# Pairwise products as 64-row halves read from a bag-major feature tile, with whole-block PSUM copies and moves on two queues

## The chip, the cores and the metric

One core of one Trainium2 chip runs the kernel. The metric is device time in microseconds (us), the lower the better. The engines are PE (TensorE), DVE (VectorE), ACT (ScalarE), POOL (GpSimd) and SP (SyncE, which here issues transfers).

## What is computed

A recommendation model on 2048 bags (samples). A bottom MLP makes a vector x of 64 numbers for each bag, 26 tables give one pooled row of 64 numbers each, and the products of every pair among these 27 features go with x into a top MLP:

```python
x = relu(dense_x @ W_bot0 + b_bot0); x = relu(x @ W_bot1 + b_bot1); x = relu(x @ W_bot2 + b_bot2)
pooled = vmap(_emb_bag_sum)(emb_tables, sparse_idx, sparse_off)   # 26 x 2048 x 64
T = concatenate([x[:, None, :], transpose(pooled, (1, 0, 2))], axis=1)
Z = einsum('bik,bjk->bij', T, T)
li, lj = triu_indices(27, k=1)                                    # 351 pairs
z = concatenate([x, Z[:, li, lj]], axis=1)                        # 415 numbers a bag
y = relu(z @ W_top0 + b_top0)                                     # 512
y = relu(y @ W_top1 + b_top1)                                     # 256
return sigmoid((y @ W_top2 + b_top2)[:, 0])
```

All of it is float32. One float32 product on PE is two passes in the trace, each with its own weight load.

## The kernel before

**Table stage.** For each of the 26 tables POOL gathers 16 blocks of 128 rows by indirect transfers (416 of them, L352), DVE builds membership matrices (L470) and PE sums the rows into bags (L712), turns the result (L694), and ACT writes it to `featT` (`copy_turned`, L540). `featT` has the 64 numbers of a feature in partitions 0 to 63 for bags 0 to 1023 and in 64 to 127 for bags 1024 to 2047. The bottom MLP (L678, L682, L687) runs between the tables.

**Products stage.** The bags go in 8 chunks (`c`) of 2 x 128 bags, a chunk in 8 units (`u`) of 4 groups, a group being 4 bags of each half. Per unit and per chunk:

- DVE stages 8 groups at a time (`stage`, L232 to L240): `still` holds 4 bags of 32 feature columns, `moving` the same features of both halves side by side, each with zeros in the other half's partitions. `featT` is feature-major, so this is a transposing copy.
- PE makes one product a group (`gram_unit`, L255): 128 rows, 128 columns of `still`, 208 of `moving`.
- ACT copies three of the four bags' 32-partition squares from PSUM to `pairs`, DVE the fourth (`copy_unit`, L221). PSUM holds two units, so unit `u+2` waits for the copies of unit `u`.
- After the chunk's 8 units SP issues 20 transfers (`shuffle`, L304 and L307) that pack the useful products into `z`, six blocks of 128 rows for the top MLP. `z` and `pairs` have two slots, by the parity of the chunk.
- PE runs the 7 tiles of the top MLP of chunk `c-2` after the units 1 to 7 of chunk `c` (`top_tile`, L667): four with six products each (`wt0` by `z`), two with four, one with two. ACT takes each result (L585, L588, L592). The tiles of chunks 6 and 7 come after the last unit.

The order on every engine is that of the code. The loop over chunks is unrolled for chunks 0, 1, 6 and 7 and a hardware loop for the four between (`each_chunk`).

Of the kernel before, what the change touches and what calls it, by code (L numbers as in the profile page):

```python
# [49 lines left out]
MOVES = QUAD * (QUAD + 1)  # L50
GB = 2 * SUB * QUAD
# [6 lines left out]
def build(nc, off, idx, tables, xT, Wb0, bb0, Wb1, bb1, Wb2, bb2, Wt0, bt0, Wt1, bt1, Wt2, bt2, out):  # L58
    with ExitStack() as ctx:
# [38 lines left out]
        def parts(tile, *widths):  # L98
# [27 lines left out]
        wb0 = wb0[0:DENSE, :]  # L126

        late = featT[:, (FEA - 8) * HALF:]
        TN = T * NB
        PW = STEPS + LAG  # L130
        (thr_raw, thr_i, lo_i, hi_i, idx_raw, idx_base, passed, block_end, k_of_step, k_int, off0, thr) = parts(
            late, B, TN, TN, TN, TN, TN, (NB - 1) * PW, NB, 32, 32, 1, B + 1)
# [39 lines left out]
        zeros_ready = sem("zeros_ready")  # L172
        staged = sem("staged")
# [3 lines left out]
        shuffled = [sem("shuffled_a"), sem("shuffled_b")]  # L177
        x_placed = sem("x_placed")
# [47 lines left out]
        def bags_of(at, rows_of, first, end):  # L226
            return featT[rows_of, first * HALF:end * HALF].rearrange("p (f b) -> p b f", b=HALF)[
                :, bass.ds(at, GB)]

        def stage_still(copy, at, slot, first, end):  # L230

            copy(still[:, slot, :, first:end], bags_of(at, slice(0, P), first, end))  # L232
            if first == 0:
                copy(still[:, slot, :, FEA:], bags_of(at, slice(0, P), 0, PAD))

        def stage_moving(copy, at, slot, half, first, end):

            first = max(first, 1)
            rows_of = slice(D * half, D * half + D)
            return copy(moving[rows_of, slot, :, half, :, first - 1:end - 1],  # L240
                        bags_of(at, rows_of, first, end).rearrange("p (g b) f -> p g b f", b=QUAD))
# [557 lines left out]
```

## Time and profile before

| | |
|---|---|
| median of 3 runs | 778.75 us (778.14 to 779.82) |
| the profiled execution | 778.75 us |
| its span in the trace | 776.9 us |
| busy: PE, weight loads, DVE, ACT, POOL | 677.1, 603.3, 458.7, 227.4, 406.8 us |
| table stage, to the first product | 0 to 552.8 us |
| products stage | 552.8 to 776.9 us |

The span is what the trace shows, first to last instruction. 1.85 us of the execution's own time lie around it. A matmul's row begins where PE takes the instruction up and ends with its last result, so rows of neighbours overlap; what counts is the step from one start to the next.

### The profile page before, as it was taken

Reading aid. Unit: us, or ns where it says so; the run is one execution under the profiler, and the core shown is the slowest. Engines: PE = TensorE matmul, PEld = TensorE weight load, DVE = VectorE, ACT = ScalarE, POOL = GpSimd, SP = SyncE. Lnnn points to the kernel's source line nnn. Section 1 sums busy time; section 2 is a strip of 40 time slices with the busy share of each in tenths; the row PEclk is TensorE's granted clock in tenths of the full one; section 3 lists DMA queues with packets and bytes.
Section 4 is the critical chain, followed back from the end, with each engine's and each line's share of the span. In section 5 each row is a group of like instructions: output and inputs, shape, how many; then the busy total and the mean of one; then the engine's idle time right before and its main releaser. Section 6 shows DMA issues by size and latency. Waiting matters only on the chain.

```text
span 776.9 us, 15121 instructions
## 1 busy us (share of the span) xinstructions
PE 677.1 (87%) x4040; PEld 603.3 (78%) x4041; DVE 458.7 (59%) x1589; ACT 227.4 (29%) x434; POOL 406.8 (52%) x432
## 2 busy tenths in 40 slices
PE   0498778888889898989898989988889999999997
PEld 0487677777788787878777877867778889888976
DVE  7767666655664646566546565666895664556300
ACT  0011111111111112112212121211586766666531
POOL 6777777777777777777777777774000000000000
PEclk9997555555555858585858585755999999999999
DMA  5111111111111111111111111110011101110110
GB/s 156 27 27 26 26 25 25 27 25 27 26 27 27 27 27 25 27 26 27 26 26 26 27 25 25 27 26 14 29 32 41 28 19 27 36 24 20 29 36 0
DMA packets 39406, 22.77 MB, mean 29 GB/s; under 512 B 31377, under 2 KB 32545, under 8 KB 39214
## 3 DMA queue, kind: packets, MB, share of 16 engines
q0 software_dynamic: 13312, 13.66, 7.9%
q1 hardware_dynamic: 26068, 8.78, 4.8%
q8 instruction: 16, 0.26, 0.1%
q14 instruction: 10, 0.07, 0.0%
HBM read 16.88 MB, written 0.01 MB: 22 GB/s over the span
## 4 chain that ended last, share of the span: by engine, by line
PE 47%; POOL 28%; issue 14%; DVE 4%; DMA 3%; SPq 2%; ACT 1%; DVEq 1%; POOLq 0%; ACTq 0%
POOL loop L352 27%; PE ps L712 16%; PE ps L667 15%; PE ps L255 9%; DMA loop<-tables,idx_slot 3%; PE ps L678 2%; PE ps L682 2%; SPq L304 1%; PE ps L694 1%; DVE pairs L445 1%; DVE featT L402 1%; DVE featT L403 1%; DVE loop L470 0%; ACT pairs L221 0%; PE ps L640 0%
## 5 line engine op out<-in xcount | busy, mean ns | idle before, releaser
L352 POOL DMA_INDIRECT loop<-tables,idx_slot x416 | 401.3, 965 | 129.0 <-issue 122.5
L712 PEld LDWEIGHTS ps<-loop 128*128 128x128 f32 x1612 | 304.8, 285 | 64.5 <-issue 57.3
L712 PE MATMUL ps<-loop 128*128 (+1 forms) x1612 | 322.9, 376 | 30.0 <-DVE loop L470 16.2
L470 DVE TENSOR_SCALAR loop<-iota_l,bag_base,seg 128x128 f32<-128x128 bf16 x806 | 230.8, 372 | 112.7 <-issue 56.9
L221 ACT COPY pairs<-ps 32x208 f32<-32x208 f32 x192 | 98.0, 510 | 38.0 <-PE ps L255 35.9
L255 PE MATMUL ps<-moving,still 128*128 128x208 f32 x512 | 99.7, 342 | 7.1 <-DVE pairs L221 5.4
L255 PEld LDWEIGHTS ps<-moving,still 128*128 128x128 f32 x512 | 90.1, 190 | 14.5 <-DVE moving L240 5.8
L445 DVE TENSOR_SCALAR pairs<-iota_l,lo_slot 128x128 bf16<-128x128 bf16 x432 | 88.5, 302 | 4.6 <-DVE lo_slot L440 4.6
L667 PE MATMUL ps<-z,wt 128*128 128x256 f32 x384 | 87.3, 379 | 0.6 <-issue 0.6
L667 PEld LDWEIGHTS ps<-z,wt 128*128 128x128 f32 x384 | 72.5, 190 | 10.1 <-issue 1.5
L221 DVE COPY pairs<-ps 32x208 f32<-32x208 f32 x64 | 31.8, 516 | 67.2 <-PE ps L255 66.4
L540 ACT COPY featT<-ps 128x1024 f32 (+1 forms) x27 | 27.3, 1012 | 134.3 <-PE ps L694 134.3
L240 DVE COPY moving<-featT 64x832 f32 (+3 forms) x68 | 57.3, 842 | 0.5
L449 DVE TENSOR_SCALAR seg<-ps 128x16 f32<-128x16 f32 x27 | 4.7, 174 | 88.1 <-PE ps L642 88.1
L521 ACT COPY idx_slot<-idx_all 128x8 int32 (+1 forms) x56 | 10.8, 197 | 143.5 <-PE ps L712 141.3
L529 ACT ACTIVATE z<-ps,bias 128x256 f32<-128x256 f32 x32 | 15.1, 473 | 119.6 <-PE ps L678 119.6
L694 PE MATMUL ps<-ident,loop 128*128 128x128 f32 x216 | 44.4, 375 | 0.0
L682 PE MATMUL ps<-z 128*128 128x256 f32 x128 | 42.9, 494 | 0.0
L694 PEld LDWEIGHTS ps<-ident,loop 128*128 128x128 f32 x216 | 39.9, 213 | 0.4 <-issue 0.2
L678 PE MATMUL ps<-pairs,z 13*128 (+1 forms) x64 | 38.3, 700 | 0.0
L704 PE MATMUL ps<-zeros 128*128 128x64 bf16 x52 | 7.6, 238 | 33.8 <-issue 33.8
L682 PEld LDWEIGHTS ps<-z 128*128 128x128 f32 x128 | 31.3, 257 | 5.3
(71 smaller groups left out, 332.1 us busy)
## 6 DMA issues: line engine op xcount, KB each, us to landing
loop<-tables,idx_slot POOLq DMA_INDIRECT x416, 2.4
z<-pairs SPq DMA_DIRECT2D x96, 40.0 KB
wt<-Wt SPq DMA_DIRECT2D x1, 1536.0 KB
z<-pairs SPq DMA_DIRECT2D x32, 40.5 KB
z<-Wb SPq DMA_DIRECT2D x1, 512.0 KB
loop<-Wt SPq DMA_DIRECT2D x1, 512.0 KB, 3.9
z<-pairs SPq DMA_DIRECT2D x32, 7.5 KB
featT<-idx SPq DMA_DIRECT2D x1, 208.0 KB, 2.6
```

The source lines that it names most:

```text
L221: last = copy(dst[rows_of], banks[rows_of, :, :, bag * T:(bag + 1) * T])
L240: return copy(moving[rows_of, slot, :, half, :, first - 1:end - 1], bags_of(at, rows_of, first, end).rearrange("p (g b) f -> p g b f", b=Q ...
L255: last = pe.matmul(ps[:, at:at + 2 * P].rearrange("p (h j) -> p h j", h=2)[:, :, 0:QUAD * T], still[:, slot, QUAD * group:QUAD * (group + ...
L352: g.indirect_dma_start(rows[:, par, k * D:(k + 1) * D], None, table_rows, bass.IndirectOffsetOnAxis(ap=idx_slot[:, par, k:k + 1], axis=0), ...
L445: return v.tensor_scalar(ge_lo[:, c, :], iota_l[:, :], lo_slot[:, c:c + 1], None, ALU.is_ge)
L470: last = v.tensor_scalar(member[:, s % 16, :], iota_l[:, :], bag_base[:, bass.ds(ks[s] * -1 + s, 1)], seg[:, par, bass.ds(ks[s], 1)], ALU. ...
L540: a.copy(featT[:, bass.ds(t * HALF, HALF)], bank(ACC[par], 2)).then_inc(turned_read, 1)
L667: last = mm(dst, weights, columns, start=(k == 0), stop=(k == len(pairs) - 1))
L678: mm(dst, wb0[:, i * P:(i + 1) * P], x_sb[:, bass.ds(half * HALF + c * CH, CH)], start=True, stop=True).then_inc(mlp_made, 1)
L682: last = mm(dst, wb1[:, k, (i - 4) * P:(i - 3) * P], hid0[:, k, :], start=(k == 0), stop=(k == H0 // P - 1))
L694: last = nc.tensor.transpose(bank(ACC[par], 2)[:, j * P:(j + 1) * P], pooled[:, j * P:(j + 1) * P], ident[:, :])
L712: mm(ps[:, bass.ds(ks[s] * -D + (s * D + acc * BANK), D)], member[:, s % 16, :], rows[:, par, bass.ds(ks[s] * D, D)], start=False, stop=(s ...
```

## The change

- `featT` becomes bag-major: the 27 features of a bag lie side by side (`feats`), which `copy_turned` and the last tile of the bottom MLP now write with a step of 27 numbers. `still`, `moving`, `stage` and the two zero fills of POOL go.
- A group is two products, one for each half: 64 rows, 108 columns of weights (4 bags of 27), 104 moving columns read from `featT` in place. Each half has a PSUM bank of its own.
- A unit's result is 108 partitions by 416 columns for each half; ACT copies the whole of half 0, DVE the whole of half 1. `pairs` is four times as wide.
- `z` and `wt0` have four blocks in place of six (`PARTS`; two of 122 rows, two of 128), so a top tile of the first layer has four products.
- 28 smaller transfers a chunk in place of 20: 21 on SP, the 7 of the fourth bag on POOL. ACT places x with four copies of 32 partitions in place of two of 64.
- PE's loop over chunks is unrolled; that of ACT and DVE stays.

```diff
+NZ = 4
+PARTS = ((1, 4, 0, 8), (5, 4, 8, 8), (9, 4, 16, 16), (13, 4, 32, 16), (17, 4, 48, 24), (21, 4, 72, 24), (25, 2, 96, 26))
+X_AT = 96
+K_OF = (122, 122, P, P)
...
+POOL_BAGS = 1
+SP_MOVES = (QUAD - POOL_BAGS) * len(PARTS)
+POOL_MOVES = POOL_BAGS * len(PARTS)
...
         hid1 = sb("hid1", [P, H1 // P, CH])
 
 
-        still = sb("still", [P, 2, GB, FPAD])
-        moving = sb("moving", [P, 2, GB // QUAD, 2, QUAD, T])
...
-        def copy_unit(eng, copy, cs, done, c, slot, u):
-
-            unit, par = UNITS * c + u, u % 2
-            eng.wait_ge(gram_made, unit + 5)
-
-            banks = ps[:, (4 + 2 * par) * BANK:(6 + 2 * par) * BANK].rearrange("p (g h j) -> p h g j", h=2, g=SUB)
-            dst = pairs[:, slot, :, :, u * SUB:(u + 1) * SUB].rearrange("p j h g -> p h g j")
-            for bag in cs:
-                rows_of = slice(FPAD * bag, FPAD * bag + FPAD)
-                last = copy(dst[rows_of], banks[rows_of, :, :, bag * T:(bag + 1) * T])
-            last.then_inc(done, 1)
-
-
-
-        def bags_of(at, rows_of, first, end):
...
+        def copy_unit(eng, copy, half, done, c, slot, u):
+
+            eng.wait_ge(gram_made, UNITS * c + (u + 1))
+            at = (4 + 2 * (u % 2) + half) * BANK
+            copy(pairs[0:QUAD * FEA, slot, :, half, u * SUB:(u + 1) * SUB].rearrange("p j g -> p g j"),
+                 ps[0:QUAD * FEA, at:at + SUB * QUAD * T].rearrange("p (g j) -> p g j", g=SUB)).then_inc(done, 1)
+
+        def chunk_moved(eng, slot, twice):
+
+            eng.wait_ge(shuffled[slot], 8 * SP_MOVES * twice)
+            eng.wait_ge(pool_moved[slot], 8 * POOL_MOVES * twice)
+
+        def move(queue, done, slot, bag):
+
+            for f, n, at, r in PARTS:
+                j = bag * T + f - 1
+                queue.dma_start(z[at:at + r, slot, 0:n, bag].rearrange("p n h q -> p n (h q)"),
+                                pairs[FEA * bag:FEA * bag + r, slot, j:j + n].rearrange("p n h q -> p n (h q)")
+                                ).then_inc(done, 16)
...
-            if u % 2 == 0:
-                pe.wait_ge(staged, UNITS // 2 * c + (u // 2 + 1))
-            pe.wait_ge(gram_act, unit + 1)
-            pe.wait_ge(gram_dve, unit + 1)
-            slot = u // 2 % 2
+            if unit >= 2:
+                pe.wait_ge(gram_act, unit - 1)
+                pe.wait_ge(gram_dve, unit - 1)
             for g in range(SUB):
-                group = SUB * (u % 2) + g
-                at = (4 + 2 * (u % 2)) * BANK + 2 * P * g
-                last = pe.matmul(ps[:, at:at + 2 * P].rearrange("p (h j) -> p h j", h=2)[:, :, 0:QUAD * T],
-                                 still[:, slot, QUAD * group:QUAD * (group + 1)].rearrange("p b f -> p (b f)"),
-                                 moving[:, slot, group].rearrange("p h b f -> p h (b f)"), start=True, stop=True)
+                first = HCH * c + QUAD * (SUB * u + g)
+                for half in range(2):
+                    rows_of = slice(D * half, D * half + D)
+                    bags = feats[rows_of, first:first + QUAD]
+                    at = (4 + 2 * (u % 2) + half) * BANK + QUAD * T * g
+                    last = pe.matmul(ps[0:QUAD * FEA, at:at + QUAD * T],
+                                     featT[rows_of, first * FEA:(first + QUAD) * FEA], bags[:, :, 1:], start=True, stop=True)
             last.then_inc(gram_made, 1)
...
-                sp.wait_ge(gram_act, UNITS * (c + 1) + 2)
-                sp.wait_ge(gram_dve, UNITS * (c + 1) + 2)
+                sp.wait_ge(gram_act, UNITS * (c + 1))
+                sp.wait_ge(gram_dve, UNITS * (c + 1))
                 if c >= 2:
                     sp.wait_ge(top_made, 7 * c - 3)
-                else:
-                    sp.wait_ge(zeros_ready, 2)
-                for bag in range(QUAD):
-                    at = FPAD * bag
-                    for m in range(QUAD):
-                        r, n = (FEA, NJ) if m == 0 else (FPAD, NJ - 1)
-                        sp.dma_start(z[FPAD * m:FPAD * m + r, slot, 0:n, bag].rearrange("p n h q -> p n (h q)"),
-                                     pairs[at:at + r, slot, PAD + m:PAD + m + QUAD * (n - 1) + 1:QUAD].rearrange(
-                                         "p n h q -> p n (h q)")).then_inc(shuffled[slot], 16)
-                    sp.dma_start(z[FEA:FPAD, slot, :, bag].rearrange("p n h q -> p n (h q)"),
-                                 pairs[at + FEA:at + FPAD, slot, 0:NJ].rearrange(
-                                     "p n h q -> p n (h q)")).then_inc(shuffled[slot], 16)
+                for bag in range(QUAD - POOL_BAGS):
+                    move(sp, shuffled[slot], slot, bag)
...
-            g.memset(moving[0:D, :, :, 1], 0.0).then_inc(pool_step, 1)
-            g.memset(moving[D:P, :, :, 0], 0.0).then_inc(pool_step, 1)
-            pool.wait_ge(pool_step, 3)
-            pool.sem_inc(zeros_ready, 1)
-            pool.wait_ge(mlp_read, 7 * NCH + 1)
-            g.memset(z[32:D, :, NJ - 1].rearrange("p s b h q -> p s (b h q)"), 0.0).then_inc(zeros_ready, 1)
+            for c in range(NCH):
+                pool.wait_ge(gram_act, UNITS * (c + 1))
+                pool.wait_ge(gram_dve, UNITS * (c + 1))
+                if c >= 2:
+                    pool.wait_ge(top_made, 7 * c - 3)
+                for bag in range(QUAD - POOL_BAGS, QUAD):
+                    move(g, pool_moved[c % 2], c % 2, bag)
...
-            def stage(at, slot, first=0, end=FEA):
-
-                stage_still(v.tensor_copy, at, slot, first, end)
-                for half in range(2):
-                    last = stage_moving(v.tensor_copy, at, slot, half, first, end)
-                if end == FEA:
-                    last.then_inc(staged, 1)
-
-
-            dve.wait_ge(turned_read, T + 1)
-            for batch in range(2):
-                stage(GB * batch, batch, 0, T)
-            dve.wait_ge(turned_read, T + 2)
-            for batch in range(2):
-                stage(GB * batch, batch, T)
-
             def chunk(c, slot, first, last):
                 if not first:
-                    dve.wait_ge(shuffled[slot], 8 * MOVES * (c - slot))
+                    chunk_moved(dve, slot, c - slot)
                 for u in range(UNITS):
-                    if u % 2 == 0 and not (first and slot == 0 and u == 0) and not (last and u == UNITS - 2):
-                        dve.wait_ge(gram_made, UNITS * c + u + 4)
-                        stage(HCH * c + GB * (u // 2 + 1), (u // 2 + 1) % 2)
-                    copy_unit(dve, v.tensor_copy, (3,), gram_dve, c, slot, u)
+                    copy_unit(dve, v.tensor_copy, 1, gram_dve, c, slot, u)
 
...
-                    a.activation(featT[D * half:D * half + D, bass.ds(c * CH, CH)], src[0:D, :],
-                                 ACT.Relu, bias=bias[0:D, cb2:cb2 + 1]).then_inc(mlp_read, 1)
+                    a.activation(feats[D * half:D * half + D, bass.ds(c * CH, CH), 0], src[0:D, :], ACT.Relu,
+                                 bias=bias[0:D, cb2:cb2 + 1]).then_inc(mlp_read, 1)
...
-                a.copy(featT[:, bass.ds(t * HALF, HALF)], bank(ACC[par], 2)).then_inc(turned_read, 1)
+                a.copy(feats[:, :, bass.ds(t, 1)], bank(ACC[par], 2).rearrange("p (b f) -> p b f", f=1)).then_inc(turned_read, 1)
...
-                    copy_unit(act, a.copy, (0, 1, 2), gram_act, c, slot, u)
+                    copy_unit(act, a.copy, 0, gram_act, c, slot, u)
                     if u and not first:
                         top_tile(c - 2, slot, u - 1)
                 for half in range(2):
-                    x = a.copy(z[D:P, slot, NJ - 1, :, half, :],
-                               featT[D * half:D * half + D, bass.ds(c * HCH, HCH)].rearrange("p (q b) -> p b q", b=QUAD))
+                    for part in range(2):
+                        d0 = D * half + 32 * part
+                        x = a.copy(z[X_AT:P, slot, NZ - 2 + part, :, half, :],
+                                   feats[d0:d0 + 32, bass.ds(c * HCH, HCH), 0].rearrange("p (q b) -> p b q", b=QUAD))
                 x.then_inc(x_placed, 1)
...
-                    pairs = [(wt0[:, n, i * P:(i + 1) * P], zc[:, n]) for n in range(NJ)]
+                    pairs = [(wt0[0:k, n, i * P:(i + 1) * P], zc[0:k, n]) for n, k in enumerate(K_OF)]
...
-            pe.wait_ge(zeros_ready, 1)
+            pe.wait_ge(turned_read, T + 2)
             pe.wait_ge(mlp_read, 7 * NCH + 1)
 
 
@@ -744,9 +700,9 @@
                         top_tile(c - 2, slot, u - 1)
                 if first and slot:
                     pe.wait_ge(top_in, 16)
-                    pe.wait_ge(zeros_ready, 2)
-
-            each_chunk(pe, chunk)
+
+            for c in range(NCH):
+                chunk(c, c % 2, c < 2, c == NCH - 1)
```

On PE, chunk 2 (the first with top tiles) before, from its unit 1; `ps<-moving,still` is a product, `ps<-z,wt` a top tile:

```order
L652 REGISTER_ALU [waits x_placed]
L655 ISA [waits shuffled_a]
L667 MATMUL ps<-z,wt 128x256 [waits top_read]
L667 MATMUL ps<-z,wt 128x256 x5
L248 REGISTER_ALU
L249 REGISTER_ALU [waits staged]
L255 MATMUL ps<-moving,still 128x2x104 [waits gram_dve,gram_act]
L255 MATMUL ps<-moving,still 128x2x104 x3
L655 REGISTER_ALU
```

and the same place in the changed program, from the first top tile:

```order
L623 MATMUL ps<-z,wt 128x256 [waits pool_moved_a,top_read,shuffled_a,x_placed]
L623 MATMUL ps<-z,wt 128x256 x3
L242 MATMUL ps<-featT 108x104 [waits gram_dve,gram_act]
L242 MATMUL ps<-featT 108x104 x7
L623 MATMUL ps<-z,wt 128x256 [waits top_read]
L623 MATMUL ps<-z,wt 128x256 x3
L242 MATMUL ps<-featT 108x104 [waits gram_dve,gram_act]
L242 MATMUL ps<-featT 108x104 x7
```

The 4 products of a unit have become 8 smaller ones, a top tile has 4 products for 6, and the register work of the loop is gone. On SP, the first transfers of chunk 0 before:

```order
L304 DMA z<-pairs 27x6x64 [waits zeros_ready,gram_dve,gram_act]
L304 DMA z<-pairs 32x5x64 x3
L307 DMA z<-pairs 5x6x64
L304 DMA z<-pairs 27x6x64
L304 DMA z<-pairs 32x5x64 x3
```

and now:

```order
L225 DMA z<-pairs 8x4x64 [waits gram_dve,gram_act]
L225 DMA z<-pairs 8x4x64
L225 DMA z<-pairs 16x4x64 x2
L225 DMA z<-pairs 24x4x64 x2
L225 DMA z<-pairs 26x2x64
```

The transfers are of 8 to 26 partitions and wait for the copies alone. On POOL, where nothing stood after the gathers but three fills, every chunk now has this (here chunk 2):

```order
L225 DMA z<-pairs 8x4x64 [waits top_made,gram_dve,gram_act]
L225 DMA z<-pairs 8x4x64
L225 DMA z<-pairs 16x4x64 x2
L225 DMA z<-pairs 24x4x64 x2
L225 DMA z<-pairs 26x2x64
```

These are the seven moves of the fourth bag, beside SP's 21.

## Rows read from the trace of the kernel before

**Rows 1.** The page, parts 1 and 2: span and granted clock in 40 slices
```profile
span 776.9 us, 15121 instructions
...
PEclk9997555555555858585858585755999999999999
```

**Rows 2.** Stretches of the products stage: start and end, length, busy times, clock, DMA
```profile
552.00:585.00 33.00, 27.23 (x143) 24.65 (x144) 27.75 (x49) 26.03 (x52) 0.49 (x1) 1.00 0.15 38
585.00:741.00 156.00, 155.33 (x781) 139.31 (x780) 89.10 (x140) 102.90 (x199) 0.00 (x0) 1.00 0.13 27
741.00:777.00 36.00, 30.30 (x136) 24.10 (x134) 0.00 (x0) 8.90 (x18) 0.00 (x0) 1.00 0.09 20
```

**Rows 3.** The page, part 5: costliest groups, two rows
```profile
L352 POOL DMA_INDIRECT loop<-tables,idx_slot x416 | 401.3, 965 | 129.0 <-issue 122.5
...
L540 ACT COPY featT<-ps 128x1024 f32 (+1 forms) x27 | 27.3, 1012 | 134.3 <-PE ps L694 134.3
```

**Rows 4.** Groups by form, 552 to 742 us
```profile
L255 PE MATMUL ps<-moving,still 128*128 128x208 f32 x512 | 99.7, 342 | 7.1 <-DVE pairs L221 5.4 <-POOL z L363 1.4 <-issue 0.3
L221 ACT COPY pairs<-ps 32x208 f32<-32x208 f32 x192 | 98.0, 510 | 38.0 <-PE ps L255 35.9
L255 PEld LDWEIGHTS ps<-moving,still 128*128 128x128 f32 x512 | 90.1, 190 | 14.5 <-DVE moving L240 5.8 <-issue 2.7 <-ACT pairs L221 2.3
...
L221 DVE COPY pairs<-ps 32x208 f32<-32x208 f32 x64 | 31.8, 516 | 67.2 <-PE ps L255 66.4
L240 DVE COPY moving<-featT 64x832 f32 x32 | 28.1, 878 | 0.2
```

**Rows 5.** Timeline of PE in a middle chunk: start, length (us), instructions
```profile
641.22 1.57 PE L255 MATMUL ps<-moving,still 128*128 128x208 f32 x8
642.62 2.75 PE L667 MATMUL ps<-z,wt 128*128 128x256 f32 x12
645.22 0.34 PE L255 MATMUL ps<-moving,still 128*128 128x208 f32 x1
```

**Rows 6.** Timeline around the start of the products stage
```profile
541.57 3.68 PE L712 MATMUL ps<-loop 128*128 x32
...
551.39 0.47 ACT L534 ACTIVATE featT<-ps,bias 64x256 f32<-64x256 f32 x1
...
552.76 3.05 PE L255 MATMUL ps<-moving,still 128*128 128x208 f32 x16 [1.44 <-POOL z L363]
...
585.05 1.28 ACT L221 ACT_TABLE_LOAD   x1 [0.74 <-DMA z<-pairs]
```

**Rows 7.** Timeline of PE at two places of the table stage
```profile
300.37 0.55 PE L640 MATMUL ps<-lt_hi,ones 128*128 128x16 bf16 x16
...
353.82 0.50 PE L712 MATMUL ps<-loop 128*128 x3
354.25 0.69 PE L678 MATMUL ps<-pairs,z 13*128 x2
354.88 0.55 PE L712 MATMUL ps<-loop 128*128 x3
```

**Rows 8.** Timeline of SP's queue: one early load, then moves of chunks
```profile
3.46 1.57 SPq L282 DMA_DIRECT2D bias<-bb  x3
...
715.08 2.81 SPq L304 DMA_DIRECT2D z<-pairs  x4
...
741.30 2.81 SPq L304 DMA_DIRECT2D z<-pairs  x4
744.15 0.81 SPq L307 DMA_DIRECT2D z<-pairs  x1
...
755.55 0.81 SPq L307 DMA_DIRECT2D z<-pairs  x1
```

**Rows 9.** Timeline of PE in the last 20 us
```profile
756.06 1.02 PE L667 MATMUL ps<-loop,wt 128*1 128x256 f32 x4 [0.56 <-ACT loop L588]
...
757.66 10.60 PE L667 MATMUL ps<-z,wt 128*128 128x256 f32 x48 [0.57 <-issue]
```

More of the change, by code:

```diff
@@ L49 @@
 RUN = HCH // QUAD
-MOVES = QUAD * (QUAD + 1)
-GB = 2 * SUB * QUAD
+POOL_BAGS = 1
+SP_MOVES = (QUAD - POOL_BAGS) * len(PARTS)
+POOL_MOVES = POOL_BAGS * len(PARTS)
 BANK = 512
@@ L67, in build @@
         featT = sb("featT", [P, FEA * HALF])
-        wt0 = sb("wt0", [P, NJ, Y0])
-        z = sb("z", [P, 2, NJ, QUAD, 2, RUN])
-        pairs = sb("pairs", [P, 2 * T * 2 * RUN])
+        wt0 = sb("wt0", [P, NZ, Y0])
+        z = sb("z", [P, 2, NZ, QUAD, 2, RUN])
+        pairs = sb("pairs", [P, 2 * QUAD * T * 2 * RUN])
         hid1 = sb("hid1", [P, H1 // P, CH])
-        still = sb("still", [P, 2, GB, FPAD])
-        moving = sb("moving", [P, 2, GB // QUAD, 2, QUAD, T])
         NR = NB * D
@@ L114, in build @@
         wt1 = wt1.rearrange("p (k n) -> p k n", n=Y1)
-        x_sb, ge_lo = parts(pairs, B, NB * P // 2)
+        feats = featT[:, :].rearrange("p (b f) -> p b f", f=FEA)
+        TN = T * NB
+        PW = STEPS + LAG
+        (x_sb, ge_lo, wb0, wb1, wb2, hid0,
+         thr_raw, thr_i, lo_i, hi_i, idx_raw, idx_base, passed, block_end, k_of_step, k_int, off0, thr) = parts(
+            pairs, B, NB * P // 2, H0, H0 // P * H1, H1 // P * D, H0 // P * CH,
+            B, TN, TN, TN, TN, TN, (NB - 1) * PW, NB, 32, 32, 1, B + 1)
         x_sb = x_sb[0:DENSE, :]
         ge_lo = ge_lo.bitcast(BF16).rearrange("p (c l) -> p c l", l=P)
-        pairs = pairs[:, :].rearrange("p (s j h q) -> p s j h q", s=2, j=T, h=2)
-        early = z[:, :, :, :, :, :].rearrange("p s n b h q -> p (s n b h q)")
-        wb0, wb1, wb2, hid0 = parts(early, H0, H0 // P * H1, H1 // P * D, H0 // P * CH)
+        wb0 = wb0[0:DENSE, :]
         wb1 = wb1.rearrange("p (k n) -> p k n", n=H1)
@@ L125, in build @@
         hid0 = hid0.rearrange("p (m c) -> p m c", c=CH)
[L126 to L132, printed above, removed]
+        pairs = pairs[:, :].rearrange("p (s j h q) -> p s j h q", s=2, j=QUAD * T, h=2)
         thr_raw, thr_i, lo_i, hi_i, idx_raw, idx_base, k_int = (
@@ L171, in build @@
         mlp_read = sem("mlp_read")
-        zeros_ready = sem("zeros_ready")
-        staged = sem("staged")
         gram_made = sem("gram_made")
@@ L177, in build @@
         shuffled = [sem("shuffled_a"), sem("shuffled_b")]
+        pool_moved = [sem("pool_moved_a"), sem("pool_moved_b")]
         x_placed = sem("x_placed")
@@ L226, in bags_of @@
-        def bags_of(at, rows_of, first, end):
[L227 to L241, printed above, removed]
+        def copy_unit(eng, copy, half, done, c, slot, u):
[3 more added lines that the diff above has]
+                 ps[0:QUAD * FEA, at:at + SUB * QUAD * T].rearrange("p (g j) -> p g j", g=SUB)).then_inc(done, 1)
@@ L597, in chunk @@
                 if not first:
-                    act.wait_ge(shuffled[slot], 8 * MOVES * (c - slot))
+                    chunk_moved(act, slot, c - slot)
                 for u in range(UNITS):
-                    copy_unit(act, a.copy, (0, 1, 2), gram_act, c, slot, u)
+                    copy_unit(act, a.copy, 0, gram_act, c, slot, u)
                     if u and not first:
@@ L620, in _ @@
             pe.sem_inc(mlp_read, 1)
-            pe.sem_inc(gram_made, 4)
-            pe.sem_inc(gram_act, 2)
-            pe.sem_inc(gram_dve, 2)
             pe.sem_inc(top_made, 7)
@@ L651, in top_tile @@
                     pe.wait_ge(x_placed, c + 1)
-                    pe.wait_ge(shuffled[slot], 8 * MOVES * (c + (2 - slot)))
+                    chunk_moved(pe, slot, c + (2 - slot))
                 if i < 4:
@@ L768 @@
     w0 = np.asarray(L0_rec_W_top0)
-    wt0 = np.zeros((P, NJ, Y0), w0.dtype)
+    wt0 = np.zeros((P, NZ, Y0), w0.dtype)
     row = D
@@ L774 @@
         for j in range(i + 1, FEA):
-            n, m = divmod(j - 1 - PAD, QUAD)
-            at = (32 * m + i, n) if j > PAD else (FEA + i, j - 1)
-            wt0[at] = w0[row]
+            f, _, at, r = [part for part in PARTS if part[0] <= j][-1]
+            wt0[at + i, j - f] = w0[row]
             row += 1
-    wt0[D:P, NJ - 1] = w0[0:D]
+    wt0[X_AT:P, NZ - 2], wt0[X_AT:P, NZ - 1] = w0[0:D // 2], w0[D // 2:D]
     data = {
```

3 lines of the change are left out of this document (removed).

## The prediction, made before the changed kernel ran

> **What bounds the kernel now.** I read the clock line, then the stretches, the groups, and the timelines of PE and SP. The table stage is paced by POOL: 416 gathers at 965 ns with some 0.3 us of issue between them [rows 3], about 520 us, and the change touches neither the gathers nor what feeds them. `copy_turned` writes with a step now, at 1.01 us [rows 3], but it has idle time ahead of it at each table; only the last one is on the path, and I charge 0 (at most 1 us, if it doubled). So all is decided from 552 us on. There PE is busy 155.3 of 156.0 us in the six middle chunks, at the full clock [rows 2], while DVE has 89 and ACT 103: the stage is PE's. Chunks follow each other at 741.30 - 715.08 = 26.2 us [rows 8]. PE's rows give the same: 8 passes of products in 642.62 - 641.22 = 1.40 us, 12 passes of a top tile in 2.60 [rows 5]. So 0.175 us for 208 columns and 0.217 for 256, or 0.85 ns a column; per chunk 8 x 1.40 + 4 x 2.60 + 2 x 8 x 0.217 + 4 x 0.217 = 26.0.
>
> **Top tiles.** 4 products for 6: 8 passes, 1.73 us each. A chunk's top part goes from 14.8 to 11.3 us, 3.5 us saved. Nothing hides this, it is PE's own time.
>
> **Products.** Per unit 16 passes of 104 columns, 0.088 us each by the rate above. The weights of a pass are 108 columns. Where the moving side has only 64 columns, the weight loads set the pace: 32 passes in 3.68 us [rows 6], less one tail, are 0.110 us for 128 columns, so 0.093 for 108. One behind the other the 16 passes take 1.49 us, 0.09 more than today. If the two halves run side by side, which have separate partitions, separate weights and separate banks, it is 0.75. Those are the two ends. No row shows two halves at once. A row that bears on it: 16 small products with full weights go in 0.55 us including a tail of 0.17 [rows 7], 25 ns each, so taking instructions up is no limit. The halves alternate every two passes, and nothing in the rows but the array itself could tie them together; I take 0.75, with little more than even odds against 1.49. The Trainium skill (TensorE: Matmul & The Clock Gate, "The mechanism") says that matmuls in different row groups overlap, starting some 4 ns apart; by that the unit is the 0.75. The same section says that a weight load overlaps a running matmul only if their row groups differ. Here the trace disagrees: loads of 190 ns in the same rows as the running product [rows 4] leave a pace of 0.175. By the rule each half would take 4 x 2 x (0.093 + 0.088) = 1.45 us a unit, side by side with the other, and the time would be that of the first rival.
>
> **A price that the diff does not show.** Products now use 64 rows of the array and top tiles 128, and PE changes between them 7 times a chunk and back. The nearest rows are the 13-row products of the bottom MLP [rows 7]: the 64-column product before stops streaming at 353.82 + 0.50 - 0.17 = 354.15; the two 256-column passes end at 354.25 + 0.69 - 0.17 = 354.77 and so began at 354.34; the three passes behind end streaming at 355.26 and began at 354.98. So 0.19 us into the small form and 0.21 out of it, against nothing between products and top tiles today. 7 x 0.40 = 2.8 us a chunk.
>
> Chunk on PE: 8 x 0.75 + 11.3 + 2.8 = **20.1 us** (26.1 if one behind the other).
>
> **Copies.** ACT does one copy of 416 elements for three of 208 at 510 ns, DVE one for one at 516 [rows 4]. By ACT's 1012 ns for 1024 elements [rows 3] against 510, more elements cost 0.6 ns each: 0.64 us; doubled it would be 1.02. I take 0.9 for both. With 7 results of the top MLP and four small copies of x, ACT has some 13 us a chunk and DVE 7: hidden below 20. DVE's staging (0.88 us for each `moving` copy [rows 4]) goes; it was hidden in the middle chunks, but not in chunks 0 and 1.
>
> **Moves.** SP needs 20 issues from 741.30 to 756.36, and PE starts on what they brought at 757.66 [rows 8, 9]: 0.75 us each and 1.2 us to land. The 32-partition ones take 2.81 / 4 = 0.70. I take that for the new ones: 21 x 0.70 + 1.2 = 15.9 us (the loads at the start, 1.57 us for three, would make 12.2; at 0.85 it is 19.1). Below the chunk's 20.1, so hidden in the middle. It shows twice: between chunk 0 and 2, since chunk 2 reuses the slot of chunk 0, and at the end. POOL's 7, at the 1.25 us of a gather, take 8.8 and are hidden behind SP's 21.
>
> **The sum**, in the trace's time. The last write of x ends at 551.86 and the first product starts at 552.76, after a fill by POOL [rows 6]; without it 552.0. Chunk 0: 8 units, each bound by a copy and its hand-over, 1.0, and the last copy: 560.5. Its moves: 576.4 (585.05 now [rows 6]). PE idles some 7 us before that, and if its clock falls to the half level for a few us then, as it does in the table stage [rows 1], 2.5 us are lost. Chunks 2 to 7: 576.4 + 2.5 + 6 x 20.1 = 699.5. Last copy and moves: + 0.9 + 15.9 = 716.3. Top tiles of chunk 7 to the end: 776.9 - 757.7 = 19.2 today [rows 1, 9], less 3.5 = 15.7: 732.0. With the 1.85 us around the span **734 us**. The profiled execution before, 778.75, is also the median. Its own range, from the ends of the moves' price, of the clock's dip and the copies': 722 to 745.
>
> **Rivals.**
> 1. *The halves run one behind the other*, the array or the weight path taking one at a time. For it: every row shows one product at a time and one load ahead at most. Chunk 26.1. Chunk 0 ends at 565.3, moves 581.2, + 6 x 26.1 = 737.8, + 0.9 + 15.9 + 15.7 + 1.85 = **772**. Only the start, the last top tiles and the end gain.
> 2. *The moves become the pace*: SP's issues at 1.0 us with queueing behind POOL's, or POOL's at 3 us. For it, nothing in the rows except that 30 elements take 0.81 us to issue and 160 take 0.70 [rows 8], so size doesn't shorten them. At 1.0 a chunk's moves are 21.7 with the answer's issue, in SP's order: 560.5 + 8 x 21.7 + 15.7 + 1.85 = **752**.
> 3. *Slower: PE's clock.* In the table stage, with 64 columns behind each weight load, PE is mostly granted the half level, 1.2 GHz [rows 1], although it is busy; in the products stage today it is full all along [rows 2]. Products on half the rows could bring the half level into this stage. A chunk would be 2 x (6.0 + 11.3) + about 4 = 38.6 us and the kernel end near **860**. Without gain it is from a chunk of 27.2 us on (581.2 + 6 x 27.2 + 34.4 = 778.8), that is from 38% of a chunk at the half level, or at the full clock from 0.102 us a pass. Against it: today's units with PE idle a fifth of the time (chunks 0 and 1, 27.2 of 33.0 us busy [rows 2]) kept the full clock, and the top tiles between stay as wide.
>
> **Chances.** Forecast 0.47, rival 1 0.33, rival 2 and a part overlap of the halves together 0.08, rival 3 or another slow product 0.09, a draw 0.03. The range 722 to 777 takes in the first three. Faster by over 0.2% (what a measurement of this kernel can tell from no change) 0.88, within it 0.03, slower 0.09.
>
> **What would show it.** Right: starts of the two halves' passes a few ns apart, 16 passes in about 0.75 us; a gap of 0.2 us at each change of form; SP's first issues of a chunk 20 us apart; PE idle 6 to 8 us ahead of chunk 2; the full clock in the middle. Wrong: 1.5 us a unit (rival 1); PE waiting for moves in the middle chunks (2); a clock of half (3). The forecast hangs on the two halves above all, 37 us between its ends, then on the issue time of the moves: 0.25 us more an issue is 5 us more at each of the two places where it shows.

## The result, and the profile after

The changed kernel takes 738.52 us (median of 4 runs, 736.89 to 741.16) against 778.44 for the kernel before: a ratio of 0.9502, 95% interval 0.9448 to 0.9555. The forecast was 734, so the median is 4.5 us above it. The profiled execution is the longest of the four, 741.16 us, with a span of 739.3; the comparison with the sum is made against that span, where the forecast was 732.0. The last turned table is copied from 550.32 us on in this profile and from 550.35 on in the one before, so the whole difference of the two spans, 776.9 - 739.3 = 37.6 us, lies behind the table stage.

The page, parts 1 and 2, against [rows 1]:

```profile
span 739.3 us, 15598 instructions
...
PEclk9975655555555756758585756658589899999998
```

The products stage in stretches cut where the granted clock changes (start and end, length, busy times with counts, clock, DMA), against [rows 2]:

```profile
554.60:558.00 3.40, 3.40 (x42) 3.37 (x40) 2.31 (x3) 2.31 (x3) 0.00 (x0) 0.51 0.34 120
558.00:578.40 20.40, 13.26 (x232) 11.96 (x230) 11.18 (x14) 14.39 (x22) 7.96 (x14) 1.00 0.13 26
578.40:585.30 6.90, 3.88 (x10) 2.73 (x12) 1.58 (x2) 2.96 (x4) 0.00 (x0) 0.51 0.10 20
585.30:721.80 136.50, 127.40 (x1093) 99.01 (x1093) 39.46 (x46) 77.63 (x122) 23.52 (x42) 1.00 0.11 23
721.80:725.20 3.40, 3.40 (x8) 2.77 (x9) 0.00 (x0) 0.00 (x0) 0.00 (x0) 0.50 0.00 1
```

Through the long fourth stretch the clock is full and PE is busy 127.4 of 136.5 us, where before it had hardly a gap. Of the 9.1 us in which it idles, 3.5 are three waits for ACT at chunk boundaries, 4.45 the wait for the last moves, and 1.1 two waits for ACT between the last tiles; all are read below. Three short stretches are at the half level: in chunk 0, around the wait for the first moves, and in the first passes of the last top tiles. PE had idled 2.15, 7.31 and 4.45 us ahead of them. At the full clock the three would save half of PE's busy time in them, 1.7 + 1.9 + 1.7 = 5.3 us at most.

Groups of instructions from 553 to 722 us, different shapes apart (count | busy, mean ns | idle before, releaser), against [rows 4]:

```profile
L242 PE MATMUL ps<-featT 64*108 64x104 f32 x1024 | 63.0, 268 | 8.5 <-ACT pairs L213 5.3 <-ACT featT L491 2.1 <-DVE pairs L213 0.7
L242 PEld LDWEIGHTS ps<-featT 64*108 64x108 f32 x1024 | 54.7, 176 | 24.8 <-issue 13.2 <-ACT pairs L213 8.8 <-ACT featT L497 2.6
L213 DVE COPY pairs<-ps 108x416 f32<-108x416 f32 x64 | 54.6, 871 | 103.4 <-PE ps L242 94.7 <-DMA z<-pairs 8.6
L213 ACT COPY pairs<-ps 108x416 f32<-108x416 f32 x64 | 54.3, 874 | 19.3 <-PE ps L242 19.1
...
L225 POOL DMA_DIRECT2D z<-pairs x56 | 31.5, 570 | 141.3 <-PE ps L623 107.8 <-ACT pairs L213 28.1 <-DVE pairs L213 5.2
```

and from the page's costliest groups, against [rows 3]:

```profile
L328 POOL DMA_INDIRECT loop<-tables,idx_slot x416 | 404.3, 972 | 129.0 <-issue 121.6
...
L497 ACT COPY featT<-ps 128x1024 f32 (+1 forms) x27 | 59.2, 2193 | 134.2 <-PE ps L650 134.2
```

A whole-block copy takes 0.87 us on either engine, a move issued by POOL 0.57, and the strided `copy_turned` 2.19 us, where the dense one took 1.01. The gathers are as they were.

The start of the stage (start, length, instructions, idle before and its releaser), against [rows 6]:

```profile
550.32 2.19 ACT L497 COPY featT<-ps 128x1024 f32<-128x1024 f32 x1 [0.40 <-PE ps L650]
552.53 0.76 ACT L491 ACTIVATE featT<-ps,bias 64x256 f32<-64x256 f32 x1
...
553.44 5.88 PE L242 MATMUL ps<-featT 64*108 64x104 f32 x80 [2.15 <-ACT featT L491]
...
563.54 32.91 SPq L225 DMA_DIRECT2D z<-pairs  x42
...
581.42 3.75 PE L623 MATMUL ps<-z,wt 122*128 122x256 f32 x8 [7.31 <-issue]
```

A middle chunk, PE alone and then the other engines at the boundary to the next chunk, against [rows 5]:

```profile
641.65 1.01 PE L242 MATMUL ps<-featT 64*108 64x104 f32 x16
642.58 1.02 PE L623 MATMUL ps<-loop,wt 128*1 128x256 f32 x4
643.54 1.77 PE L242 MATMUL ps<-featT 64*108 64x104 f32 x32
...
643.71 1.28 ACT L549 ACT_TABLE_LOAD   x1 [0.15 <-PE ps L623]
...
645.01 0.72 ACT L549 ACTIVATE loop<-ps,bias 1x256 f32<-1x256 f32 x1
...
645.24 2.00 PE L623 MATMUL ps<-z,wt 122*128 122x256 f32 x8
645.75 1.72 ACT L563 COPY z<-featT 32x128 f32 x4
647.49 1.57 ACT L213 COPY pairs<-ps 108x416 f32<-108x416 f32 x2
...
648.40 1.01 PE L242 MATMUL ps<-featT 64*108 64x104 f32 x16 [1.17 <-ACT pairs L213]
```

Two readings. First, a unit: a run of 32 passes is 0.76 us longer than one of 16 (1.77 - 1.01), so that is what 16 passes take. The single records show how (start in us, from 641.82 on; by the program's order they alternate between the two halves):

```
641.823 MATMUL    641.829 MATMUL
641.918 MATMUL    641.924 MATMUL
642.013 MATMUL    642.019 MATMUL
```

A pass of either half starts every 95 ns, and the other half's 6 ns behind it. Second, the boundary: after the last unit ACT has a table load, the sigmoid of the answer and the four copies of x, 3.7 us in a row, before it can take the next chunk's first products out of PSUM. PE has run two units and one top tile ahead and waits 1.17 us for it. A row like this stands at three boundaries (606.23, 627.33 and 648.40), each with a table load close ahead (at 627.33 it stands behind the copies of x); at the ends of chunks 5 and 6, behind the loop, ACT has no table load and PE no wait.

SP's queue, against [rows 8]:

```profile
622.53 16.75 SPq L225 DMA_DIRECT2D z<-pairs  x21
...
643.63 16.45 SPq L225 DMA_DIRECT2D z<-pairs  x21
...
664.70 16.21 SPq L225 DMA_DIRECT2D z<-pairs  x21
...
684.54 16.21 SPq L225 DMA_DIRECT2D z<-pairs  x21
...
704.38 16.21 SPq L225 DMA_DIRECT2D z<-pairs  x21
```

A chunk's moves begin when its copies end, so these starts are the chunk's pace: 643.63 - 622.53 and 664.70 - 643.63 are 21.1 us in the loop, 684.54 - 664.70 and 704.38 - 684.54 are 19.84 outside it. The moves take 0.77 to 0.80 us each to issue.

PE at the end, against [rows 9]:

```profile
721.79 8.84 PE L623 MATMUL ps<-z,wt 122*128 122x256 f32 x32 [4.45 <-issue]
```

PE waits 4.45 us for the last moves, and the 32 passes behind take 8.84 us, 1.7 of it the half clock. The rest to the end is 739.3 - 721.79 = 17.5 us.

### The profile page after: what moved, and what is told of

Its sections match the earlier page's. It is cut to its first block, busy times and chain, and to the rows that moved or that the text cites. A ratio compares the mean times of both kernels' runs of the same rounds, so it can differ in the third digit from the quotient of the medians.

```text
span 739.3 us, 15598 instructions
## 1 busy us (share of the span) xinstructions
PE 629.8 (85%) x4424; PEld 545.8 (74%) x4425; DVE 388.8 (53%) x1455; ACT 224.8 (30%) x322; POOL 437.8 (59%) x485
## 3 DMA queue, kind: packets, MB, share of 16 engines
q0 software_dynamic: 15104, 14.56, 10.2%
## 4 chain that ended last, share of the span: by engine, by line
PE 64%; POOL 12%; issue 10%; DVE 5%; DVEq 4%; ACT 3%; DMA 2%; ACTq 0%; POOLq 0%
PE ps L668 28%; PE ps L623 13%; POOL loop L328 12%; PE ps L242 6%; PE ps L638 6%; PE ps L634 4%; PE ps L650 3%; DVEq L187 3%; DMA loop<-tables,idx_slot 2%; DVE loop L446 1%; PE ps L598 1%; PE ps L596 1%; PE ps L643 1%; ACT pairs L213 1%; DVE pairs L421 1%
## 5 line engine op out<-in xcount | busy, mean ns | idle before, releaser
L213 DVE COPY pairs<-ps 108x416 f32<-108x416 f32 x64 | 54.6, 871 | 103.4 <-PE ps L242 94.7
L497 ACT COPY featT<-ps 128x1024 f32 (+1 forms) x27 | 59.2, 2193 | 134.2 <-PE ps L650 134.2
L623 PE MATMUL ps<-z,wt 122*128 122x256 f32 (+1 forms) x256 | 65.7, 405 | 11.8 <-issue 11.8
L242 PEld LDWEIGHTS ps<-featT 64*108 64x108 f32 x1024 | 54.7, 176 | 24.8 <-issue 13.2
L242 PE MATMUL ps<-featT 64*108 64x104 f32 x1024 | 63.0, 268 | 8.5 <-ACT pairs L213 5.3
L623 PEld LDWEIGHTS ps<-z,wt 122*128 122x128 f32 (+1 forms) x256 | 48.7, 199 | 21.4 <-issue 12.8
L213 ACT COPY pairs<-ps 108x416 f32<-108x416 f32 x64 | 54.3, 874 | 19.3 <-PE ps L242 19.1
L638 PE MATMUL ps<-pairs 128*128 128x256 f32 x128 | 44.5, 509 | 0.0
L634 PE MATMUL ps<-pairs 13*128 (+1 forms) x64 | 38.4, 701 | 0.0
L638 PEld LDWEIGHTS ps<-pairs 128*128 128x128 f32 x128 | 32.1, 263 | 5.5
```

The costliest lines, as they stand in the source:

```text
L213: copy(pairs[0:QUAD * FEA, slot, :, half, u * SUB:(u + 1) * SUB].rearrange("p j g -> p g j"), ps[0:QUAD * FEA, at:at + SUB * QUAD * T].rea ...
L242: last = pe.matmul(ps[0:QUAD * FEA, at:at + QUAD * T], featT[rows_of, first * FEA:(first + QUAD) * FEA], bags[:, :, 1:], start=True, stop= ...
L497: a.copy(feats[:, :, bass.ds(t, 1)], bank(ACC[par], 2).rearrange("p (b f) -> p b f", f=1)).then_inc(turned_read, 1)
L623: last = mm(dst, weights, columns, start=(k == 0), stop=(k == len(pairs) - 1))
L634: mm(dst, wb0[:, i * P:(i + 1) * P], x_sb[:, bass.ds(half * HALF + c * CH, CH)], start=True, stop=True).then_inc(mlp_made, 1)
L638: last = mm(dst, wb1[:, k, (i - 4) * P:(i - 3) * P], hid0[:, k, :], start=(k == 0), stop=(k == H0 // P - 1))
```

## Experiments

My theory: the halves run side by side as long as their passes alternate closely; a chunk is PE's time, and the moves and copies show only at the start and at the end, and at one boundary a chunk. The rivals were that the order of the halves doesn't matter, that SP's queue sets the pace, and that the change of form costs nothing, so that the top tiles alone explain the gain. The ratios below are against the kernel before on the same chip.

One thing has to be known for reading the differences. The last turned table is copied from 546.40 to 550.35 us on in the profiles of this study, though no experiment changes anything ahead of it, so a difference of medians holds some us that the edit did not make. Free of it is the stretch from the start of that copy to the end of the span, in us:

| kernel | stretch | against the changed one |
|---|---|---|
| before | 226.6 | +37.6 |
| changed | 189.0 | |
| `e1_halves_in_turn` | 209.3 | +20.3 |
| `e8_two_groups_in_turn` | 194.4 | +5.4 |
| `e2_all_on_sp` | 212.5 | +23.5 |
| `e3_two_on_pool` | 176.3 | -12.7 |
| `e4_six_products` | 208.8 | +19.8 |
| `e5_tiles_in_pairs` | 178.8 | -10.2 |
| `e6_x_on_dve` | 185.7 | -3.2 |
| `e7_all_together` | 164.9 | -24.0 |

**The halves one after the other** (`e1_halves_in_turn`): in `gram_unit` the loop over the halves goes outside.

```diff
-            for g in range(SUB):
-                first = HCH * c + QUAD * (SUB * u + g)
-                for half in range(2):
+            for half in range(2):
+                for g in range(SUB):
+                    first = HCH * c + QUAD * (SUB * u + g)
```

> The changed kernel, but a unit's four products of half 0 all come ahead of the four of half 1, where they alternated. Theory: the overlap of the halves needs neighbours in different rows of the array; now only the border between the halves has that, so 16 passes take about 1.45 us for 0.76 at 0.095 us a pass. Chunks 2 to 7 gain 8 x 0.7 us each, 33 us, chunks 0 and 1 about 3 more between them: 773 to 777 us, a chunk of 25.9 us for 20.3. Rival: a product of 64 rows is quicker in itself, whatever stands beside it: no change, 738 us.

Measured 759.13 us, 0.9755 [0.9717, 0.9793]: 20.6 us of the gain are lost by the order alone, with the same instructions. It is less than the 773 to 777 that I expected. Timeline of PE:

```profile
641.92 1.47 PE L242 MATMUL ps<-featT 64*108 64x104 f32 x16
643.32 1.99 PE L623 MATMUL ps<-loop 128*128 128x256 f32 x8
```

A unit is 0.46 us longer, not 0.74. The single records say why: half 1's first pass starts at 642.391, together with half 0's fifth (642.385), so four of each half's eight passes still run in pairs. Where a half is alone (642.100, 642.195, 642.290), its passes start every 95 ns too. So the gain comes from the pairing, not from products of 64 rows being quicker in themselves, and where the halves pair up they go at twice the rate. The reading that fits is that PE works some four passes ahead, no further.

**Two groups of each half in turn** (`e8_two_groups_in_turn`): the same, but with blocks of four passes.

```diff
-            for g in range(SUB):
+            for pair, half, one in ((p, h, o) for p in range(2) for h in range(2) for o in range(2)):
+                g = 2 * pair + one
...
-                for half in range(2):
+                if True:
```

> The changed kernel, but two groups of half 0 (four passes), then two of half 1, and so on. With all four groups in turn (eight passes) the second half's loads began when the first half had four passes to go. Theory of a look-ahead of some four passes: blocks of four overlap almost fully, 0.75 to 0.85 us a unit, 738 to 743 us. Rival, the halves overlap only next to the border however far PE looks: blocks of four give 1.1 to 1.2 us a unit, 755 to 760 us.

743.41 us, 0.9551 [0.9520, 0.9581]. Timeline of PE:

```profile
640.71 1.09 PE L243 MATMUL ps<-featT 64*108 64x104 f32 x16
```

The row is 0.08 us longer than the 1.01 of the changed kernel, so 16 passes take 0.83 us against 0.75. So blocks of four are nearly within the look-ahead and blocks of eight are not, which fits the reading of the first run.

**All moves on SP** (`e2_all_on_sp`):

```diff
-POOL_BAGS = 1
+POOL_BAGS = 0
```

> The changed kernel, but all 28 moves of a chunk are issued by SP, none by POOL. Theory of the issue rate: 0.78 us each, so 21.9 us a chunk and 0.65 for the answer, more than PE's 20.3: SP becomes the pace, chunks come 22.5 us apart, and the two places where moves are exposed cost 5.5 us more each. 563.5 + 8 x 21.9 + 6 x 0.65 + 1.2 + 17.5 + 1.85 = 763 us. Rival: the issue is not what counts, the transfers are, and they are the same: 738 to 740 us. Between them, if SP's queue runs ahead enough to hide it in the middle: 749 us.

763.82 us, 0.9815 [0.9769, 0.9860]. SP's queue:

```profile
628.24 21.62 SPq L225 DMA_DIRECT2D z<-pairs  x28
649.90 0.65 SPq L290 DMA_DIRECT2D out<-loop  x1
650.66 23.08 SPq L225 DMA_DIRECT2D z<-pairs  x28
```

It has no gap left, and a chunk is 22.4 us (650.66 - 628.24) or more: 28 issues of 0.77 to 0.82 and the answer's. The second queue is worth some 24 us here. My second rival, the moves as the pace, would have been right with one queue.

**Two bags' moves on POOL** (`e3_two_on_pool`):

```diff
-POOL_BAGS = 1
+POOL_BAGS = 2
```

> The changed kernel, but POOL moves two of the four bags, so each queue issues 14 moves a chunk. Theory of the issue rate: SP 14 x 0.78 = 11.0 us, POOL 14 x 0.57 = 8.0, landed after 12.2 us for 17.4 to 17.9. Chunk 2 starts 5.5 us earlier with a shorter dip of the clock ahead of it, the last top tiles start right behind those of chunk 6 (4.3 us earlier) at the full clock (1.7 us more). The middle stays at 20.3. 726 to 728 us. Rival: the moves are bound by the transfers or by POOL's own work behind its issues: 735 to 740 us.

725.45 us, 0.9316 [0.9284, 0.9348], 13 us below the changed kernel. Timeline of SP's queue:

```profile
674.90 10.79 SPq L225 DMA_DIRECT2D z<-pairs  x14
...
694.74 10.79 SPq L225 DMA_DIRECT2D z<-pairs  x14
```

and of PE:

```profile
573.32 1.97 PE L623 MATMUL ps<-z,wt 122*128 122x256 f32 x8 [2.39 <-issue]
...
707.63 7.19 PE L623 MATMUL ps<-z,wt 122*128 122x256 f32 x32
```

The pace of the middle chunks is the same, 694.74 - 674.90 = 19.84. The gain is at the two places where moves show. From SP's first issue to the first top tile it is 573.32 - 560.36 = 13.0 us, where it was 17.9; at the end PE waits for nothing, 707.63 - 694.74 = 12.9 for 17.4. And both groups of tiles now run at the full clock (1.97 for 3.75, 7.19 for 8.84); PE idles 2.39 us before the first, where it idled 7.31, and not at all before the second. 4.9 + 4.5 + 1.8 + 1.65 = 12.9 is the whole gain. The two queues don't hold each other up: 14 issues take 0.77 us each on SP and, by POOL's rows, 0.56 on POOL.

**Six products to a top tile again** (`e4_six_products`):

```diff
-                    pairs = [... for n, k in enumerate(K_OF)]
+                    pairs = [... for n, k in list(enumerate(K_OF)) + [(2, P), (3, P)]]
```

> The changed kernel with the last two products of each first-layer top tile made twice, so six products as before the change (the outputs count those two blocks double). Theory: PE sets the middle, so each chunk costs 4 x 4 x 0.217 = 3.47 us more; in chunk 6 it hides behind the moves of chunk 7. 7 x 3.47 = 24 us: 762 to 763 us, a chunk of 23.8 us. Rival: the moves set the middle chunks already (17.4 us of 20.3 and their waits), and part of it is hidden: 745 to 755 us.

759.39 us, 0.9733 [0.9691, 0.9776], where I expected 762 to 763. Timeline of PE at a chunk boundary:

```profile
608.07 1.01 PE L242 MATMUL ps<-featT 64*108 64x104 f32 x16 [0.31 <-ACT pairs L213]
```

A chunk written out takes 23.3 us, 3.47 more, as 16 passes of 0.217 should. In the loop it is only 2.6 more (23.68): the one top tile that PE has between its lead and the unit that waits is now 0.87 us longer (4 x 0.217), and the wait shrinks from 1.17 to 0.31. So PE's wait there ends with ACT, at a fixed time. That hides 2.6 us at the three boundaries. And in front of the last top tiles PE now idles 1.0 us for 4.45 and they run at the full clock, which gives back 1.7: the two are why the time is below what I expected.

**Top tiles in pairs** (`e5_tiles_in_pairs`), on PE and ACT alike:

```diff
-                    if u and not first:
-                        top_tile(c - 2, slot, u - 1)
+                    if u % 2 and not first:
+                        for i in range(u - 1, min(u + 1, 7)):
+                            top_tile(c - 2, slot, i)
```

> The changed kernel, but the seven top tiles of a chunk come two at a time, behind units 1, 3, 5 and 7 (PE and ACT), so PE changes its form 4 times a chunk and back for 7. Theory of the price of 0.39 us a round trip: 1.2 us a chunk less. And since two units and two tiles now stand between the end of a chunk and the first product that waits for ACT, the 1.2 us that PE waits there in chunks 2 to 5 goes too. 6 x 1.2 + 4 x 1.2 = 12 us: 726 us. Rival, the boundary wait alone was the loss and the changes of form cost nothing: 734 us. Rival, two products stages in a row wait for the copies instead: 738 us or more.

728.61 us, 0.9348 [0.9313, 0.9383]. Timeline of PE:

```profile
643.21 1.77 PE L242 MATMUL ps<-featT 64*108 64x104 f32 x32
644.91 3.73 PE L624 MATMUL ps<-z,wt 122*128 122x256 f32 x16
```

PE changes form four times a chunk and back instead of seven. A chunk is 18.71 us everywhere: 19.84 less 3 x 0.38, and in the loop the wait of 1.2 us is gone too, since two top tiles, 3.5 us, now stand between PE's lead of two units and the unit that waits for ACT. That is 6 chunks x 1.13 = 6.8 us and three waits of 1.2, together 10.4; measured are 9.9. I had expected 12, with four waits in place of three.

**The copies of x on DVE** (`e6_x_on_dve`): the four copies move from the end of ACT's chunk to the end of DVE's, behind a wait for the top tiles that read the slot.

```diff
+                if not first:
+                    dve.wait_ge(top_made, 7 * c - 3)
...
-                        x = a.copy(z[X_AT:P, slot, NZ - 2 + part, :, half, :], ...
+                        x = v.tensor_copy(z[X_AT:P, slot, NZ - 2 + part, :, half, :], ...
```

> The changed kernel, but the four copies of x at a chunk's end (1.72 us) are made by DVE, which waits there for the top tiles that read the slot. Theory: PE's 1.17 us wait at the boundary of chunks 2 to 5 comes from ACT, which has the table load, the sigmoid and these copies between two copies of products; without the 1.72 it is gone. 4 x 1.2 = 5 us: 734 us, the loop's chunks at 19.9 to 20.0 for 21.1. Rival: the wait hangs on the sigmoid and its table load, or on the loop's own branch: 737 to 739 us.

735.55 us, 0.9446 [0.9413, 0.9479]. This interval overlaps that of the changed kernel (0.9448 to 0.9555), so the times alone don't show a gain; the profile does. Timeline:

```profile
639.86 1.28 ACT L557 ACT_TABLE_LOAD   x1 [0.15 <-PE ps L625]
...
641.16 0.72 ACT L557 ACTIVATE loop<-ps,bias 1x256 f32<-1x256 f32 x1
...
641.68 1.64 ACT L213 COPY pairs<-ps 108x416 f32<-108x416 f32 x2
...
643.31 0.84 PEld L242 LDWEIGHTS ps<-featT 64*108 64x108 f32 x16 [0.33 <-ACT pairs L213]
643.31 1.01 PE L242 MATMUL ps<-featT 64*108 64x104 f32 x16
```

The table load is still there, but the copies out of PSUM follow the sigmoid directly, and the gap on the row of PE's weight loads (0.33) is that of every change of form. All middle chunks take 19.84, and the stretch from the last turned copy on is 3.2 us shorter, about the three waits (3.6). So it is the sum of load, sigmoid and copies that made ACT late: taking away the copies, as here, or the load, as behind the loop, is enough.

**All together** (`e7_all_together`): two bags on POOL, tiles in pairs, and the last turned table copied half by ACT and half by DVE, since there it is on the path. The first two edits are those above; the third:

```diff
-            copy_turned(1, T)
+            act.wait_ge(turned, T + 1)
+            a.copy(feats[:, 0:BANK, T:FEA], ...).then_inc(turned_read, 1)
...
+            dve.wait_ge(turned, T + 1)
+            v.tensor_copy(feats[:, BANK:HALF, T:FEA], ...).then_inc(last_read, 1)
```

> The changed kernel with three edits: two bags moved by POOL (14 and 14 moves, 725.5 us alone), top tiles in pairs, and the last turned table copied half by ACT and half by DVE, where ACT's 2.19 us stood on the path. If each gives what it gives alone, 13 + 12 + 1.1 us: 712 us. If moves or copies become the wait in the shorter chunks (19 us), 715 to 722 us.

712.42 us, 0.9144 [0.9113, 0.9176], the fastest version: 26 us below the changed kernel, 66 below the one before. Timeline:

```profile
546.76 1.18 ACT L541 COPY featT<-ps 128x512 f32<-128x512 f32 x1 [0.40 <-PE ps L657]
546.76 1.17 DVE L464 COPY featT<-ps 128x512 f32<-128x512 f32 x1 [4.09 <-PE ps L657]
...
548.87 1.77 PE L243 MATMUL ps<-featT 64*108 64x104 f32 x32 [1.13 <-ACT featT L496]
...
557.84 42.83 SPq L226 DMA_DIRECT2D z<-pairs  x42
...
570.64 5.38 PE L630 MATMUL ps<-z,wt 122*128 122x256 f32 x16 [2.25 <-issue]
```

The two halves of the copy take 1.18 us together for 2.19, PE waits 2.25 us for chunk 0's moves where it waited 7.31, and chunks follow at 18.71. The products start 4.6 us earlier than in the changed kernel's profile; only 1.0 of that is the copy. The rest is the table stage, whose last copy starts at 546.76 in this profile and at 550.32 in that of the changed kernel. So the time came out as expected partly by luck: from that copy on the gain is 24.0 us, where I had added up 26.

The clock shows two things here. Chunk 0, behind a wait of PE of 1.13 us in place of 2.15, stays at 1.00 and takes 557.84 - 548.87 = 9.0 us for 10.1, so the dip there cost 1.1 us. And the first top tiles fall to the half level again: 16 passes take 5.38 us, where at the full clock they take 3.73 (`e5_tiles_in_pairs`, at 644.91). PE had idled 2.25 us before them, but in `e3_two_on_pool` 2.39 us, and there the clock stayed full. So the idle time just before doesn't tell by itself whether the clock falls; what decides it stays open.

## Why the prediction held, step by step, and where it missed

By terms, against the profiled span. Each row is the predicted and the measured time between the same two events (the first is a point in time), and the differences add up to 739.3 - 732.0.

| stretch | predicted | measured | difference |
|---|---|---|---|
| to the first product | 552.0 | 553.44 | +1.4 |
| chunk 0, to its copies' end | 8.5 | 10.1 | +1.6 |
| its moves, landed | 15.9 | 17.9 | +2.0 |
| clock dip and chunks 2 to 7, last copy | 124.0 | 122.96 | -1.0 |
| last moves, landed | 15.9 | 17.4 | +1.5 |
| last top tiles to the end | 15.7 | 17.5 | +1.8 |

- **Halves side by side: right**, 0.75 us a unit. This was the choice on which 37 us hung, and the first experiment shows that it is not free: it needs passes that alternate. The Trainium skill (TensorE: Matmul & The Clock Gate, "The mechanism") has tiles in different rows start some 4 ns apart; the trace agrees in kind, with 6 ns. The pace of each half, 95 ns for a 108-column weight and a 104-column pass, is the 0.093 that I had scaled from the rows of the 64-column products. The same page ("Step-by-step: what each phase is for") lets PE pull a weight load ahead also where it goes to a second buffer; these rows agree with that and not with the stricter rule that the prediction weighed, since loads of 172 ns in the rows of a running pass leave a pace of 95. The buffer itself no row shows.
- **Change of form: right**, predicted 0.19 + 0.21, and the runs with pairs give 0.38 for both. No timeline of before had such a pair in this stage; the price came from the bottom MLP's small products. It makes 2.7 us of a chunk. The Trainium skill (TensorEngine Tiling (Array Packing), "Key Properties") says that changing the tiling mode drains the engine, and the gap of 0.2 us each way, about a run's tail, agrees with that.
- **Top tiles: right**, 3.5 us a chunk; the fourth experiment gives 3.47.
- **A chunk of 20.1: right on PE, wrong at the boundary.** Outside the loop it is 19.84. In the loop it is 21.1, and the step that failed is that ACT, with "some 13 us a chunk", is "hidden below 20". The amount was right (13.2 us busy from 643.63 to 664.70, 12.0 from 664.70 to 684.54, a copy of 0.87 us for 0.9), but it is not spread evenly: 3.7 us stand together at the boundary, and PE's lead of two units doesn't cover them. The three waits cost 3.6 us. The row still ends at -1.0, and that is partly luck: against these 3.6 us stand two units of chunk 2 that PE did while it waited for the first moves (1.5 us), the last top tile in chunk 7, which comes behind its last products and so doesn't delay their copies (1.0), both of which I had not counted, a dip 0.6 cheaper, and 20.1 being 0.26 high six times (1.6).
- **`copy_turned`: mis-sized.** I charged 0 and named 1 us "if it doubled". It doubled, 2.19 us, and the last one puts 1.2 us on the path; the MLP's last write, 0.76 for 0.47 us with the same kind of step in what it writes, adds 0.3. That is the first row of the table. The other 26 were hidden, as predicted.
- **Moves: issue 0.77 to 0.80 us for 0.70**, mis-sized, 1.5 to 2.0 us at each of the two places. I had taken the 0.70 of the 32-partition moves. In the single records of the moves from 704.38 on, those of 8 partitions take about 0.70 us, those of 16 take 0.62, and those of 24 and 26 take 0.82. Landing took the 1.2. On POOL I was off the other way, 0.57 for 1.25 us: issuing a plain move there is much cheaper than a gather. It stayed hidden, but it is what makes the even split the better one.
- **Clock: one dip predicted, three seen.** The one before chunk 2 cost 1.9 us (2.5 predicted). Those in chunk 0 and in the last tiles were missed. The first cost 1.1 by the chunk 0 of `e7_all_together`, most of the second row; the other 1.65 by the tiles of `e3_two_on_pool`, nearly all of the last row. The third rival, half the clock in the middle chunks, did not come: 1.00 from 585.3 to 721.8.
- **Rivals.** The halves in turn were given 772; when forced by the order they give 759, since half of their passes still pair up. Moves as the pace gave 752 by a queue that is too slow; with one queue alone it is 764.

The median lies 2.6 us below the profiled execution, whose table stage was the longest in the profiles of the changed kernel and its variants, as the start of the last copy (550.32) shows; that may be the difference, but the other executions have no profile.

## What to carry to other kernels

Small products on separate rows of the array run at twice the rate if the two halves alternate product by product (every two passes) in the program; with blocks of eight passes more than half of that gain is lost. Changing between 64-row and 128-row products costs 0.4 us there and back, so put products of one form together. Count an engine's load not per iteration but at the boundary of one, where its odd jobs stand in a row, and where transfers show at the start and end of a pipeline, share them between queues by their issue times.

## What the runs showed that I had not expected

- ACT writing 1024 fp32 elements with a step of 108 bytes between them takes 2.19 us for 1.01 when dense; ACT and DVE take 1.18 and 1.17 for 512. The Trainium skill (SBUF — State Buffer, "Door 1: The DMA port swizzle (why `[64,N]` ≈ `[32,N]`)") says that each access that crosses to a new 16-byte line pays a penalty, and the doubling agrees in kind; no run here tells the line from the step as such.
- PE pairs passes of the two halves up to about four passes apart in program order: 0.75 us a unit when alternating by two, 0.83 in blocks of four, 1.22 in blocks of eight. Whether the halves need a PSUM bank each for it, as they have here, no run tests.
- The same kind of move takes 0.77 us to issue on SP and 0.56 on POOL, and neither slows the other: SP has 0.77 with POOL issuing beside it and without.
- In the loop of the middle chunks the table load of ACT (1.28 us) comes back, four times in four chunks (581.50, 601.55, 625.13, 643.71), where the same code written out behind it has none. The same four stand in the profile of before, where they cost nothing that shows.
